# Two layers of cross-attention: the order of TensorE's work in a slot, and a third buffer of probabilities

## The edit

A slot's two halves become four parts: the row-tile work of the first unit; the weighing of both units of the slot before, and every third slot the negated maxima; the row-tile work of the second unit; then values, keys and, in layer 0, six tiles of the masked context in two slots of three. Probabilities have three buffers in place of two. In the row-tile work the shift of row group 0 comes after the fourth first pass. Values are evacuated by VectorE. The order in `held` follows the new order, and the joining of maxima, the diagonal of the negated maxima and the mask's exponential move to earlier places of their engines' slots.

```diff
@@ -390,15 +391,15 @@
 
     held = []
     for s in slots:
-        for half in range(2):
-            if chunk(s + 4):
-                held += [("first", 8 * (s + 4) + 4 * half + i) for i in range(4)]
-            if half == 1 and s % 3 == 2 and 0 <= (s + 1) // 3 < NB:
-                held.append(("neg", (s + 1) // 3))
-            if half == 0 and chunk(s + 4):
-                held.append(("values", s + 4))
-            if half == 1 and chunk(s + 6):
-                held.append(("keys", s + 6))
+        firsts = [("first", 8 * (s + 4) + i) for i in range(8)] if chunk(s + 4) else []
+        held += firsts[:4]
+        if s % 3 == 2 and 0 <= (s + 1) // 3 < NB:
+            held.append(("neg", (s + 1) // 3))
+        held += firsts[4:]
+        if chunk(s + 4):
+            held.append(("values", s + 4))
+        if chunk(s + 6):
+            held.append(("keys", s + 6))
     bank = {use: 5 + n % 3 for n, use in enumerate(held)}
     held_before = {use: held[n - 3] for n, use in enumerate(held) if n > 2}
 
...
@@ -452,21 +453,21 @@
                                   T.qbd[b % 2][rows, :, :].rearrange("r h q -> r (h q)"), start=(t == 0), stop=False,
                                   skip_group_check=True)
 
-            def shift(u):
+            def shift(u, groups):
                 b = u // 6
                 if u % 6 == 0:
                     pe.wait_ge(mvr_ready, b + 1)
                 for t in range(2):
                     at = KP * (2 * (u % 6) + t)
                     for half in range(2):
-                        for g in (1, 2, 3, 0):
+                        for g in groups:
                             rows = slice(GR * g, GR * g + GR)
                             dst = T.psum[0:KP, g, 4 * S * t:4 * S * t + 4 * S].rearrange("k (h q) -> k h q", q=S)
                             ins = pe.matmul(dst[:, :, QH * half:QH * half + QH],
                                             T.shiftw[rows, layer, half, at:at + KP],
                                             T.mvr[b % 2][rows, :, half, :], start=False, stop=(t == 1 and half == 1),
                                             skip_group_check=True)
-                ins.then_inc(scores_ready, 1)
+                return ins
 
             def weigh(u):
                 b = u // 6
...
@@ -477,7 +478,7 @@
                 pe.wait_ge(v_copied, u // 2 + 1)
                 for k in range(2):
                     t = 2 * (u % 6) + k
-                    v, weights = T.v[b % 2][0:KP, t, :], T.probs2[u % 2][0:KP, k, :]
+                    v, weights = T.v[b % 2][0:KP, t, :], T.probs3[u % 3][0:KP, k, :]
                     for g in range(NG):
                         pe.matmul(window[32 * g:32 * g + 32, 0:3 * S], v[:, 3 * VW * g:3 * VW * g + 32],
                                   weights[:, 4 * S * g:4 * S * g + 3 * S], start=(t == 0), stop=False,
...
@@ -529,11 +530,11 @@
                 if layer == 1 or not 0 <= b < NB:
                     return
                 pe.wait_ge(ctx_landed[b % 2], 16 * (b // 2) + 16)
-                for t in ((0, 1, 2), (3, 4, 5), (6, 7), (8, 9), (10, 11))[part]:
+                for t in range(6 * part, 6 * part + 6):
                     ins = pe.matmul(window[:, MCTX:MCTX + R2], T.ctx[b % 2][0:KP, t, :],
                                     T.mkT[0:KP, t, :, :].rearrange("k l q -> k (l q)"),
                                     start=(b == 0 and t == 0), stop=(t == KT - 1), skip_group_check=True)
-                if part == 4:
+                if part == 1:
                     ins.then_inc(mctx_ready, 1)
 
             def masked_values(b):
...
@@ -559,33 +560,35 @@
                 if b == NB:
                     ins.then_inc(last_ready, 1)
 
+            def rows(u, c, i):
+                first_pass(c, i)
+                first_pass(c, i + 1)
+                if 0 <= u < NU:
+                    scores(u)
+                first_pass(c, i + 2)
+                if 0 <= u < NU:
+                    shift(u, (1, 2, 3))
+                first_pass(c, i + 3)
+                if 0 <= u < NU:
+                    shift(u, (0,)).then_inc(scores_ready, 1)
+
             for s in slots:
-                for half in range(2):
-                    u = 2 * s + half
-                    c = s + 4
-                    first_pass(c, 4 * half)
-                    first_pass(c, 4 * half + 1)
+                rows(2 * s, s + 4, 0)
+                for u in (2 * s - 2, 2 * s - 1):
                     if 0 <= u < NU:
-                        scores(u)
-                    first_pass(c, 4 * half + 2)
-                    if 0 <= u < NU:
-                        shift(u)
-                    first_pass(c, 4 * half + 3)
-                    if 0 <= u - 1 < NU:
-                        weigh(u - 1)
-                    if half == 1 and s % 3 == 2:
-                        negated((s + 1) // 3)
-                    if half == 0:
-                        values(c)
-                    else:
-                        keys(s + 6)
-                    b, part = divmod(u - 1, 6)
-                    if part < 5:
-                        masked_context(b + 1, part)
-                    if part == 1:
-                        masked_values(b)
-                    if part == 4:
-                        project(b)
+                        weigh(u)
+                if s % 3 == 2:
+                    negated((s + 1) // 3)
+                rows(2 * s + 1, s + 4, 4)
+                values(s + 4)
+                keys(s + 6)
+                b = s // 3
+                if s % 3 == 1:
+                    masked_context(b + 1, 0)
+                    masked_values(b)
+                if s % 3 == 2:
+                    masked_context(b + 1, 1)
+                    project(b)
 
         @block.scalar
         def _(act):
...
@@ -594,7 +597,7 @@
                     return
                 if h == 0:
                     act.wait_ge(scores_ready, u + 1)
-                act.activation(T.probs2[u % 2][0:KP].rearrange("k t (g c) -> k g t c", g=NG)[:, 2 * h:2 * h + 2],
+                act.activation(T.probs3[u % 3][0:KP].rearrange("k t (g c) -> k g t c", g=NG)[:, 2 * h:2 * h + 2],
                                T.psum[0:KP, 2 * h:2 * h + 2, 0:8 * S].rearrange("k g (t c) -> k g t c", t=2),
                                ACT.Exp).then_inc(probs_ready, 1)
 
...
@@ -612,13 +615,12 @@
                     end = PROJ if projected_in(b) is None else PROJ + project_cols
                     act.activation(T.win[b % 2][:, first:end], window[:, first:end], ACT.Copy)\
                        .then_inc(window_copied, 1)
-                c = s + 4
-                if chunk(c):
-                    act.wait_ge(v_ready, c + 1)
-                    act.activation(T.v[c // 3 % 2][0:KP, 4 * (c % 3):4 * (c % 3) + 4, 0:H * VW]
-                                   .rearrange("k t (h d) -> k t h d", d=VW)[:, :, :, 0:DH],
-                                   T.psum[0:KP, bank["values", c], :].rearrange("k (t h d) -> k t h d", t=4, h=H),
-                                   ACT.Copy).then_inc(v_copied, 1)
+                b = (s + 1) // 3
+                if s % 3 == 2 and 0 <= b < NB:
+                    act.wait_ge(mvr_ready, b + 1)
+                    above_zero(act, madd_ready, b - 1)
+                    act.activation(T.emask[b % 2][:, :], T.psum[:, bank["neg", b], 0:4 * S], ACT.Exp,
+                                   bias=T.mask_value[:, layer:layer + 1]).then_inc(emask_ready, 1)
                 exps(2 * s + 1, 0)
                 exps(2 * s + 1, 1)
                 c = s + 6
...
@@ -627,12 +629,6 @@
                     act.activation(T.kf[:, c // 3 % 2, CHUNK * (c % 3):CHUNK * (c % 3) + CHUNK],
                                    T.psum[:, bank["keys", c], 0:CHUNK],
                                    ACT.Identity, bias=T.bk[:, layer:layer + 1]).then_inc(k_copied, 1)
-                b = (s + 1) // 3
-                if s % 3 == 2 and 0 <= b < NB:
-                    act.wait_ge(mvr_ready, b + 1)
-                    above_zero(act, madd_ready, b - 1)
-                    act.activation(T.emask[b % 2][:, :], T.psum[:, bank["neg", b], 0:4 * S], ACT.Exp,
-                                   bias=T.mask_value[:, layer:layer + 1]).then_inc(emask_ready, 1)
 
         @block.vector
         def _(dve):
...
@@ -666,6 +662,15 @@
                                          scalar=T.firstrow[:, 0:1], in1=T.ident_q[:, :, :, :],
                                          op0=ALU.mult, op1=ALU.add).then_inc(mvr_ready, 1)
 
+            def take_values(c):
+                if not chunk(c):
+                    return
+                dve.wait_ge(v_ready, c + 1)
+                dve.tensor_copy(T.v[c // 3 % 2][0:KP, 4 * (c % 3):4 * (c % 3) + 4, 0:H * VW]
+                                .rearrange("k t (h d) -> k t h d", d=VW)[:, :, :, 0:DH],
+                                T.psum[0:KP, bank["values", c], :].rearrange("k (t h d) -> k t h d", t=4, h=H))\
+                   .then_inc(v_copied, 1)
```

(30 more changed lines are left out.)

## What the kernel has to compute

```python
def _layernorm(x, axis=-1, eps=1e-05):
    m = jnp.mean(x, axis=axis, keepdims=True)
    v = jnp.var(x, axis=axis, keepdims=True)
    return (x - m) / jnp.sqrt(v + eps)
...
    def _L0_xattn_ref(query, key, value, mask, Wq, bq, Wk, bk, Wv, bv, Wo, bo):
...
        Q = query @ Wq + bq
        K = key @ Wk + bk
        V = value @ Wv + bv
...
        scores = jnp.einsum('bhqd,bhkd->bhqk', Qh, Kh) / jnp.sqrt(jnp.asarray(HEAD_DIM, jnp.float32))
        scores = jnp.where(mask == 0, jnp.asarray(-1e+20, scores.dtype), scores)
        weights = jax.nn.softmax(scores, axis=-1)
        attn = jnp.einsum('bhqk,bhkd->bhqd', weights, Vh)
        attn = attn.transpose(0, 2, 1, 3).reshape(b, -1, D_MODEL)
        return attn @ Wo + bo
...
    # _L1_xattn_ref: the same with transposed weights and jnp.where(mask, 1e-09, scores)
    x = x + _L0_xattn_ref(_layernorm(x, axis=-1), ctx_1024, ctx_1024, mask_1x1xSxS2_ik0, ...)
    x = x + _L0_ffn_ref(_layernorm(x, axis=-1), ...)      # 32 experts, top 4, and a shared one
    x = x + _L1_xattn_ref(_layernorm(x, axis=-1), ctx_1024, ctx_1024, mask_1x1xSxS2_bk0, ...)
    x = x + _L1_ffn_ref(_layernorm(x, axis=-1), ...)      # 8 experts, top 1
    return x
```

## The kernel as it stood

| | us |
|---|---|
| time before, median of 3 | 2169.98 (2169.73 to 2174.76) |
| the profiled execution, its own time | 2177.03 |
| its span in the profile | 2175.3 |
| TensorE matmul busy (PE) | 1930.7 (89%) |
| TensorE weight load busy (PEld) | 1442.6 (66%) |
| VectorE busy (DVE) | 1335.2 (61%) |
| ScalarE busy (ACT) | 1063.2 (49%) |
| GpSimd busy (POOL) | 565.1 (26%) |

### Profiler output for the unedited kernel

The page is one execution under the profiler, slowest core; times in us unless marked ns, Lnnn a source line. Parts: engine busy times, 40 slices in busy tenths (PEclk is TensorE's granted clock), DMA queues, the critical chain, the costliest instruction groups (busy, mean ns, idle before and its releaser), DMA issues. The chain is left out here.

```text
span 2175.3 us, 71666 instructions
## 1 busy us (share of the span) xinstructions
PE 1930.7 (89%) x30766; PEld 1442.6 (66%) x30766; DVE 1335.2 (61%) x4204; ACT 1063.2 (49%) x1461; POOL 565.1 (26%) x944
## 2 busy tenths in 40 slices
PE   1599999999999999946997899999999999994697
PEld 0268888888888888833443377777777777773343
DVE  3556666666666666446555567777777777753533
ACT  0135665555665566511222266666666666662232
POOL 4013333333333333300000123333333333330000
PEclk9569999999999999967999599999999999996799
DMA  6111111211112111000000101011010110101000
GB/s 118 50 51 59 66 66 61 72 59 61 70 61 73 60 59 66 10 1 0 0 0 0 43 31 45 31 32 44 31 45 31 36 40 31 45 3 40 0 0 17
DMA packets 35866, 87.59 MB, mean 40 GB/s; under 512 B 15400, under 2 KB 22656, under 8 KB 35568
## 3 DMA queue, kind: packets, MB, share of 16 engines
q1 hardware_dynamic: 35568, 83.17, 12.1%
HBM read 82.25 MB, written 0.92 MB: 38 GB/s over the span
## 5 line engine op out<-in xcount | busy, mean ns | idle before, releaser
L647 DVE CUSTOM_DVE_ANT_0 junk<-psum,hide 112x500 bf16<-112x500 f32 x1536 | 962.3, 671 | 468.1 <-PE psum L437 468.0
L597 ACT ACTIVATE arena<-psum 125x896 f32<-125x896 f32 x768 | 662.6, 915 | 451.0 <-PE psum L465 451.0
L437 PE MATMUL psum<-k_bf,q_blocks_bf 32*112 32x500 bf16 x1536 | 463.3, 413 | 21.5 <-ACT emask L634 12.1
L451 PE MATMUL psum<-q_blocks,arena 32*125 32x224 f32 x6144 | 445.4, 363 | 12.0 <-ACT arena L597 12.0
L482 PE MATMUL psum<-arena 125*32 125x168 f32 x6144 | 336.5, 312 | 0.9 <-ACT arena L597 0.9
L451 PEld LDWEIGHTS psum<-q_blocks,arena 32*125 32x125 f32 x6144 | 311.7, 183 | 14.1 <-issue 13.9
L750 POOL CAST k_bf<-arena 128x500 bf16<-128x500 f32 x192 | 115.1, 600 | 758.3 <-ACT arena L627 758.3
L437 PEld LDWEIGHTS psum<-k_bf,q_blocks_bf 32*112 32x112 bf16 x1536 | 147.4, 124 | 141.8 <-issue 69.9
L524 PE MATMUL psum<-ctxT,w_t 128*128 128x500 f32 x384 | 222.3, 663 | 11.9 <-DMA ctxT<-in_ctx_turned 11.3
L513 PE MATMUL psum<-w_t,ctxT 128*125 128x128 f32 x1536 | 227.2, 293 | 0.2 <-DVE bankmax L647 0.2
L465 PEld LDWEIGHTS psum<-shift_rows,shiftw 32*125 32x125 bf16 x6144 | 225.9, 133 | 0.8
(11 more groups left out here) (195 smaller groups left out, 1819.1 us busy)
## 6 DMA issues: line engine op xcount, KB each, us to landing
ctxT<-in_ctx_turned SPq DMA_DIRECT2D x64, 750.0 KB, 4.3
ctx<-in_ctx SPq DMA_DIRECT2D x32, 750.0 KB
arena<-in_mask_1x1xSxS_ik SPq DMA_DIRECT2D x6, 328.1 KB
w<-in_L_ffn_W SPq DMA_DIRECT2D x3, 512.0 KB
arena<-in_L_ffn_W SPq DMA_DIRECT2D x1, 1024.0 KB, 5.6
arena<-in_L_ffn_W SPq DMA_DIRECT2D x2, 512.0 KB, 7.2
x_rows<-in_x SPq DMA_DIRECT2D x2, 448.0 KB
out_x<-x_rows SPq DMA_DIRECT2D x2, 448.0 KB
```

Of the source, the lines that this page charges most:

```text
L437: pe.matmul(T.psum[0:R2, bank[use], 0:CHUNK], T.qbf[b % 2][rows, 2 * jj:2 * jj + 2, :].rearrange("r a q -> r (a q)"), T.kbf[rows, j, :], s ...
L451: pe.matmul(T.psum[0:KP, g, 4 * S * t:4 * S * t + 4 * S], T.kf[rows, b % 2, at:at + KP], T.qbd[b % 2][rows, :, :].rearrange("r h q -> r (h ...
L597: act.activation(T.probs2[u % 2][0:KP].rearrange("k t (g c) -> k g t c", g=NG)[:, 2 * h:2 * h + 2], T.psum[0:KP, 2 * h:2 * h + 2, 0:8 * S] ...
L647: dve.tensor_tensor_reduce(out=T.junk[0:R2, n % 3, :], in0=T.psum[0:R2, bank["first", n], 0:CHUNK], in1=T.hide[0:R2, layer, CHUNK * j:CHUN ...
```

## Forecast, written ahead of the run

The prediction took both attention layers to be bound by TensorE. Per slot, -0.08 - 0.12 + 0.20 + 0.03 = +0.03 us, over 2 x 96 slots +6 us, gave 2176 us, range 2140 to 2208.

## Timing with the edit

New time over old: 0.9873, so faster.

| | before | after |
|---|---|---|
| median, us | 2172.37 (2169.73 to 2175.5) | 2145.56 (2145.19 to 2146.08) |
| profiled span, us | 2175.3 | 2143.8 |
| attention of layer 0 / layer 1, us (profiled) | 842.5 / 765.3 | 834.7 / 745.1 |
| 81 steady slots of layer 0 / layer 1, us | 672.7 / 609.4 | 671.7 / 592.2 |

The ratio is 0.9873, 95% interval 0.9855 to 0.9892: 26.8 us faster. Attention is counted from a layer's first load for keys to the end of its last load for the output projection: in the kernel before from 98 to 941 us and from 1213 to 1979 us, a little more than the stretches given above. The last row of the table goes from the 10th to the 91st group of loads for keys in each layer. It says where: the steady state of layer 0 gained 1.0 us, that of layer 1 17.2 us.

The account below looks back on a forecast made before the run.

Parts of the forecast that it names:

- The negation moves a wait for the mask's exponential from the next slot into this one; I count it as even.: Negated maxima in the slot: their wait for the mask's exponential only changes slots; no gain or loss counted.
- fewer borders: TensorE's slot, six borders before and four after: 0.08 us saved at the weighings and 0.12 at values.
- values would wait for VectorE: Values behind the second row part: their bank is now the sixth first pass's, which gives 0.20 us back.
- the shift leaves a tail: Four shift matmuls now come after the fourth first pass, issued 1.20 us into the part: estimated 0.03 us.
- Two weighings back to back: Joined weighings of a slot: 0.82 + 0.90 us, 0.08 saved.
- Values ahead of keys: Full-array work: values' loads take only 0.95 us, against 1.07 up to the next row part; 0.12 saved.
- The second row part: VectorE ends the second maximum 1.74 us after the part's start; values before could have started at 1.54.
- exps end as the second scores begin: ScalarE's exponentials and the second scores in a slot: no time was added for a wait between them.
- the evacuation of values fits in VectorE's slack: Evacuation of values moved to VectorE: it fits in that engine's slack, with no time added.
- The strongest way to the other side: Borders cost more than load gaps show, values' loads follow almost at once: 0.15 us a slot goes, 2141 us.

## Review

### Why the prediction was wrong

The forecast was 2176 us, 6 us slower, with a range of 2140 to 2208; measured were 2145.56, 26.8 us faster than the 2172.37 of before: inside the range, on the other side of no change.

**The main cause.** In layer 1 TensorE's row-tile work no longer stands still for the mask's exponential on ScalarE. (A row part below is the row-tile work of one unit: four first passes, scores and shift; its time, like the others, goes from its first weight load to that of the next part.) Before, a bank of the row-maximum pass was that of the negated maxima; ScalarE read it with the mask's exponential only after the evacuation of keys, which are TensorE's last work in the slot. In the 16 batch rows of layer 1 that have no projection behind keys, the next row part took 2.43 us instead of 1.54, in 14 others 1.77: 16 x 0.89 + 14 x 0.24 = 17.6 us. The change moves the negation between the weighings and the second row part, and the exponential ahead of the second unit's. With nothing but that exponential moved ahead of the evacuation of keys, in the kernel before, the time fell from 2170.22 to 2150.62 us (ratio 0.9912, 0.9893 to 0.9932), against 0.9873 for the whole change. Over 81 steady slots of layer 1 that edit alone takes 594.1 us, the change 592.2, the kernel before 609.4. From the 10th keys of layer 0 to the end, that is without the start, where the clock differed, the edit gives 20.5 us and the change 23.2.

**The step that failed** is the sentence "The negation moves a wait for the mask's exponential from the next slot into this one; I count it as even." That wait went from 0.24 or 0.89 us a batch row of layer 1 to 0.02 (second row part 1.81 us with a negation ahead, 1.79 without), because in the new place it lies under waits that are there anyway: loads of first passes still wait for it 59 times, 11.0 us in all, and with those other waits made shorter (the shift whole, masked work ahead of values) the row part behind a negation takes 1.70 us where others take 1.62. It was missed because one slot of one kind was read (in layer 1, from 1512.57 to 1519.56 us), of a schedule whose period is six slots: three to a batch row, and a projection in every second. The slot that was read had no such wait. The page had it: the row-maximum matmuls idle for 21.5 us, 12.1 of them for `emask`.

**Borders and what values wait for.** The forecast gave a slot 0.20 us for fewer borders (places where TensorE goes from one kind of tile to another) and took 0.23 back: values would wait for VectorE, and the shift leaves a tail. This held in substance. The steady state of layer 0, where the wait for the mask's exponential was hidden before, went from 672.7 to 671.7 us. Per slot there, the weighings save 0.13 us and the full-array work 0.15, and the row parts take back 0.28. The single terms:

- Two weighings back to back were put at 1.72 us and took 1.67, against 1.80 apart. The Trainium skill, "TensorEngine Tiling (Array Packing)", section on key properties, says that a change of the tiling mode drains TensorE. The traces agree: a weighing takes 0.90 us ahead of another kind of tile and 0.77 (1.67 - 0.90) ahead of a weighing.
- Values ahead of keys were put at 0.95 us and took 0.87 (0.96 in one slot of three), against 1.07 ahead of a row part.
- The second row part was put at 1.74 us, for VectorE, and took 1.79, and only a part of it is VectorE. The forecast said that exps end as the second scores begin. In fact the scores are loaded 0.31 us behind the part's first load, since the exponentials (1.73 us) begin 0.15 us into the two weighings (1.67) and outlast them. With masked work ahead of values, the part fell only to 1.73 us; with the shift whole as well, to 1.62.
- The tail of the split shift was put at 0.03 us without a working and took 0.02 in the first row part, but it also holds back the exponentials by 0.12 us. With the shift in one piece the change took 2136.61 us, 9 us less, of which the row parts account for 4.
- That the evacuation of values fits in VectorE's slack was right, and it matters: put back on ScalarE it made the change 31.6 us slower (2177.20 us), as row parts behind keys grew from 1.56 to 1.96 us. The Trainium skill, "TensorEngine Tiling (Array Packing)", section PSUM Bottleneck, advises to use both ScalarE and VectorE for PSUM evacuation; in this order of work these 31.6 us agree.

**The strongest way to the other side** was given as 2141 us, by borders that cost more than the load gaps show and values that follow almost at once. The time came out near it by luck, for the reason is another: borders cost 0.28 us a slot in layer 0, against 0.20 from the gaps, values do wait and take it back, and what was gained in steady slots lies almost all in layer 1 (17.2 of 18.2 us).

**What joins the parts together.** Two weighings between the row parts are not only fewer borders; they cover all but 0.2 us of the exponentials, as the banks of exact scores are single. With values joined to keys but one weighing behind each row part, the second row part took 2.32 us instead of 1.54 and the kernel 2254.97 us, 104 us more than with the mask's exponential moved alone.

Over the moved exponential alone the change gives little. The medians, 2145.56 and 2150.62 us, would make it 5 us, but the intervals of the two ratios just touch, and the executions of the second went at a lower mean granted clock (0.929 to 0.942, against 0.935 to 0.943). From the 10th keys of layer 0 to the end the profiled executions differ by 2.7 us, in the 162 steady slots by 2.1. The medians of layer 1's slots would make it 5.6 (16 batch rows of 21.68 against 21.38 us, 14 of 22.33 against 22.27); a few slots of the change are 0.4 to 1.0 us longer than the others of their kind, which takes part of it back and is not explained.

### What to carry to other kernels

In a schedule with a period, list the parts of every kind of slot before changing their order; a wait that one kind in six has in full may outweigh what the change does in all the others. When work is moved between two uses of a single-buffered PSUM bank, compare its length with the read that it must cover. A border that is removed is gained only if what follows it is ready, so read what the next part waits for, and then what it would wait for without that.

### What the runs showed of the hardware

A matmul group in column tiles of 32 takes 0.13 us less ahead of another of its kind than ahead of row tiles or the full array (0.77 against 0.90 us). Where scores wait for the exponentials that read their banks, they are loaded 0.10 to 0.12 us behind the exponentials' end (1509.62 behind 1509.52 in the change). A projection of 500 columns in fp32 (two loads) holds the next row part's loads back for 1.04 us, but full-array loads of the masked context for 0.53.
